# Six tiles of a masked-attention layer: probabilities split in rows on GpSimd and turned by DMA transposes instead of TensorE

### Which function is being tuned?

```python
def layer0(x, edges, a, qw, qb, kw, kb, vw, vb, pw, pb):      # edges are 0 or 1 in this case's data
    src, dst, val = x @ qw.T + qb, x @ kw.T + kb, x @ vw.T + vb
    scores = einsum('bnd,det,bme->bnmt', src, a, dst)
    s = take_along_axis(scores, edges[..., None], axis=-1)[..., 0]
    att = softmax(leaky_relu(s, 0.2), axis=-1)
    return (att @ val) @ pw.T + pb
# layer 1: mean over neighbours; layer 2: additive attention, masked where adj == 0
def layer3(h, adj, A):
    e = leaky_relu(einsum('bid,kd,bjd->kbij', h, A, h), 0.2)
    alpha = full(adj.shape, -9e15)
    for t in range(4): alpha = where(adj == t + 1, e[t], alpha)
    return softmax(alpha) @ h
```

### Which lines change?

For tiles 0 to 5 of layer 0, GpSimd writes both fp16 parts in rows, and the SyncE queue turns each by a DMA transpose of 128x1024 fp16 directly into the operand of the product; TensorE's transposes, ScalarE's high part and VectorE's low part are gone for these tiles. Tiles 6 and 7 and layer 3 keep the old way. The operand has three buffers instead of two. ScalarE's relu goes to a tile of its own. The mask words are made in layer 2 and no longer beside layer 0, and the eight transposes of the edge codes stand behind the twelve new ones in the SyncE queue.

```diff
+CROSSED = (0, 1, 2, 3, 4, 5)
+TURNS = 3
+ROWS_KEPT = 4
...
-    for r in range(R - 2):
+    for r in range(R - 2) if all_types else ():
         beside.setdefault((r + (r > 0), "C"), []).append(("minus", r))
...
+    for t in CROSSED if not all_types else ():
+        beside.setdefault((t + 1, "B"), []).insert(0, ("cross", t))
...
-    order += [("minus", R - 2), ("minus", R - 1)]
+    order += [("minus", R - 2), ("minus", R - 1)] if all_types else []
...
     order = [("fill",) + r0, ("fill",) + c0, ("empty",) + t[0], ("empty",) + t[1], ("fill",) + c1, ("fill",) + c2]
+    order += [("minus", r) for r in range(R)]
...
-        pT = sb("pT", [P, 2, 2, R, P], F16)
+        pT = sb("pT", [P, TURNS, 2, R, P], F16)
...
+        def crossed_rows(t):
+
+            return src_hi[:, FIRST + t % ROWS_KEPT, :], src_lo[:, FIRST + t % ROWS_KEPT, :]
+
+        def relu_half(g, hf, all_types):
+
+            if all_types:
+                return probs[:, g % 2, hf * HALF:(hf + 1) * HALF]
+            return src_lo[:, FIRST + ROWS_KEPT + hf, :].bitcast(F32)
...
-                        for r in range(R) if not all_types else ():
+                        for t in CROSSED:
+                            for part, (made, rows) in enumerate(zip((crossed_hi, crossed_lo), crossed_rows(t))):
+                                if t >= TURNS:
+                                    sp.wait_ge(out_ready, t - TURNS + 1)
+                                sp.wait_ge(made, t + 1)
+                                sp.dma_start_transpose(pT[:, t % TURNS, part], rows).then_inc(crossed_in[t], 16)
+                        for r in range(R):
                             sp.wait_ge(adj_in[r], 16)
                             sp.dma_start_transpose(codeT[:, :, r * P:(r + 1) * P], code[:, r, :]
                                                    ).then_inc(adj_turned[r], 16)
...
+                        elif ev[0] == "cross":
+
+                            t = ev[1]
+                            hi, lo = crossed_rows(t)
+                            if t >= ROWS_KEPT:
+                                pool.wait_ge(crossed_in[t - ROWS_KEPT], 32)
+                            pool.wait_ge(probs_ready, t + 1)
+                            nc.gpsimd.tensor_copy(hi, probs[:, t % 2, :]).then_inc(crossed_hi, 1)
+                            pool.wait_ge(crossed_hi, t + 1)
+                            nc.gpsimd.tensor_tensor(lo, probs[:, t % 2, :], hi, ALU.subtract).then_inc(crossed_lo, 1)
...
-                        elif ev[0] == "turn":
+                        elif ev[0] == "turn" and ev[3] in turns:
...
-                            if t < R - 1:
+                            if g not in turns:
+                                pe.wait_ge(crossed_in[g], 32)
+                            elif t < R - 1:
                                 wait_pT(pe, g, 0)
                                 wait_pT(pe, g, 1)
...
                             act.wait_ge(bias_ready, g + 1)
-                            if g >= R:
-                                act.wait_ge(turned_ready, 2 * g - 2)
+                            if g >= 2 and g - 2 not in turns:
+                                act.wait_ge(crossed_lo, g - 1)
+                            elif g >= R or g >= 2 and not all_types:
+                                act.wait_ge(turned_ready, 2 * turns.index(g - 2) + 2)
...
-                        elif ev[0] == "turn":
+                        elif ev[0] == "turn" and ev[3] in turns:
                             _, layer, t, g = ev
-                            if g >= 2:
-                                act.wait_ge(out_ready, g - 1)
+                            if g >= TURNS:
+                                act.wait_ge(out_ready, g - TURNS + 1)
...
-                            else:
+                            elif g in turns:
                                 for hf in range(2):
                                     dve.wait_ge(pT_hi_done, hi_count(g, hf))
```

More of the change, by code:

```diff
@@ L352, in pT_whole @@
         def pT_whole(g):
-            return pT[:, g % 2].rearrange("p h r i -> p (h r i)").bitcast(F32).rearrange("p (r i) -> p r i", r=R)
+            return pT[:, g % TURNS].rearrange("p h r i -> p (h r i)").bitcast(F32).rearrange("p (r i) -> p r i", r=R)
         def out_bank(t):
@@ L384, in four_graph_layers @@
         adj_turned = [sem(f"adj_turned{r}") for r in range(R)]
+        crossed_in = [sem(f"crossed_in{t}") for t in CROSSED]
+        crossed_hi, crossed_lo = sem("crossed_hi"), sem("crossed_lo")
         const_set = sem("const_set")
@@ L403, in one_pass @@
             rstds = [ev[1:] for ev in order if ev[0] == "rstd"]
+            turns = [ev[3] for ev in order if ev[0] == "turn" and (all_types or ev[3] not in CROSSED)]
             act_norms, dve_norms = [[ev[1:4] for ev in order if ev[0] == "norm" and ev[4] == engine]
@@ L544, in hi_count @@
             def hi_count(g, hf):
-                return 2 * (g - R if all_types and g >= R else g) + hf + 1
+                return 2 * (g - R if all_types and g >= R else turns.index(g)) + hf + 1
             def wait_pT(engine, g, hf):
                 if not all_types:
-                    engine.wait_ge(pT_dve, 2 * g + hf + 1)
+                    engine.wait_ge(pT_dve, 2 * turns.index(g) + hf + 1)
                 elif R <= g < 2 * R:
@@ L971, in _ @@
                                 mm.then_inc(dots_ready, 1)
-                        elif ev[0] == "turn":
+                        elif ev[0] == "turn" and ev[3] in turns:
                             _, layer, t, g = ev
                             pe.wait_ge(probs_ready, g + 1)
-                            if g == 0 and not all_types:
+                            if turns.index(g) == 0 and not all_types:
                                 pe.wait_ge(fold_lo, 2)
                             for hf in range(2):
-                                if g >= 1:
-                                    wait_pT(pe, g - 1, hf)
+                                if turns.index(g) >= 1:
+                                    wait_pT(pe, turns[turns.index(g) - 1], hf)
                                 if t == 0:
@@ L1008, in _ @@
                                         pe.wait_ge(pT_hi_done, hi_count(g, c // 4))
-                                    nc.tensor.matmul(to, pT_hi[:, g % 2, c, :], val_hi[:, c, :],
+                                    nc.tensor.matmul(to, pT_hi[:, g % TURNS, c, :], val_hi[:, c, :],
                                                      start=c == 0, stop=False)
-                                    nc.tensor.matmul(to, pT_hi[:, g % 2, c, :], val_lo[:, c, :],
+                                    nc.tensor.matmul(to, pT_hi[:, g % TURNS, c, :], val_lo[:, c, :],
                                                      start=False, stop=False)
@@ L1015, in _ @@
                                         wait_pT(pe, g, c // 4)
-                                    mm = nc.tensor.matmul(to, pT_lo[:, g % 2, c, :], val_hi[:, c, :],
+                                    mm = nc.tensor.matmul(to, pT_lo[:, g % TURNS, c, :], val_hi[:, c, :],
                                                           start=False, stop=c == R - 1)
@@ L1026, in _ @@
                                 else:
-                                    mm = three(to, (pT_hi[:, g % 2, c, :], pT_lo[:, g % 2, c, :]),
+                                    mm = three(to, (pT_hi[:, g % TURNS, c, :], pT_lo[:, g % TURNS, c, :]),
                                                (val_hi[:, c, :], val_lo[:, c, :]), c == 0, c == R - 1)
@@ L1136, in _ @@
                             act.wait_ge(picked, (2 * t + hf + 1) * (types - 1))
-                            if hf == 0 and g >= 2:
+                            if hf == 0 and g >= 2 and all_types:
                                 act.wait_ge(turned_ready, 2 * g - 2)
-                            nc.scalar.activation(probs[:, g % 2, hf * HALF:(hf + 1) * HALF], scores[:, 2 * hf, :],
-                                                 ACT.Relu, scale=4.0).then_inc(relu0, 1)
+                            nc.scalar.activation(relu_half(g, hf, all_types), scores[:, 2 * hf, :], ACT.Relu, scale=4.0
+                                                 ).then_inc(relu0, 1)
                         elif ev[0] == "front0" and ev[1] == 2:
@@ L1228, in _ @@
                                 for hf in range(2):
-                                    act.wait_ge(turned_ready, 2 * g + hf + 1)
-                                    nc.scalar.activation(pT_hi[:, g % 2, 4 * hf:4 * hf + 4, :],
+                                    act.wait_ge(turned_ready, 2 * turns.index(g) + hf + 1)
+                                    nc.scalar.activation(pT_hi[:, g % TURNS, 4 * hf:4 * hf + 4, :],
                                                          turned[:, hf, :].rearrange("p (j i) -> p j i", i=P),
@@ L1260, in leaky_half @@
                     dve.wait_ge(relu0, h + 1)
```

(12 more changed lines are left out.)

### What does the profiler show before the change?

The page is one execution under the profiler, slowest core; times in us unless marked ns, Lnnn a source line. Parts: engine busy times, 40 slices in busy tenths (PEclk is TensorE's granted clock), DMA queues, the critical chain, the costliest instruction groups (busy, mean ns, idle before and its releaser), DMA issues.

```text
span 144.6 us, 3320 instructions; the slowest of 8 cores (142.5 to 144.6 us)
## 1 busy us (share of the span) xinstructions
PE 126.1 (87%) x1193; PEld 100.2 (69%) x1193; DVE 112.9 (78%) x344; ACT 99.4 (69%) x194; POOL 52.3 (36%) x75
## 2 busy tenths in 40 slices
PE   5859999899997998989997849999489789999690
PEld 5734557475864767959996749999374467777690
DVE  0774799899889899883889659999757589878860
ACT  3146388978878576899785299940836997887830
POOL 2588035799500000552375000002580275652000
PEclk9995999999999999999999999999879999999999
DMA  4889999998000000000000000000000000002011
GB/s 97 191 167 129 131 160 168 136 211 167 0 0 0 0 5 0 0 9 0 5 0 0 5 0 0 0 7 2 0 0 0 0 5 0 0 5 73 0 39 43
DMA packets 12194, 6.33 MB, mean 44 GB/s; under 512 B 8720, under 2 KB 10896, under 8 KB 12176
## 3 DMA queue, kind: packets, MB, share of 16 engines
q1 hardware_dynamic: 11024, 4.00, 15.7%
q0 software_dynamic: 1152, 2.10, 9.9%
HBM read 5.57 MB, written 0.52 MB: 42 GB/s over the span
## 4 chain that ended last, share of the span: by engine, by line
PE 52%; DVE 21%; issue 9%; ACT 8%; DMA 3%; POOL 2%; SPq 0%; DVEq 0%; POOLq 0%; ACTq 0%
PE turned L986 7%; PE scores L558 5%; PE scores L560 4%; PE scores L559 4%; PE out_ps L558 3%; DMA xs<-in_x 3%; PE out_ps L560 3%; PE out_ps L559 3%; DVE z L1517 3%; DVE stats L1313 2%; DVE scores L1437 2%; DVE weighed_late L1517 2%; ACT probs L1214 2%; PE scores L970 2%; PE scores L966 1%
## 5 line engine op out<-in xcount | busy, mean ns | idle before, releaser
L612 POOL TENSOR_TENSOR rstd<-var_eps,minus_half 128x4 f32<-128x4 f32 (+2 forms) x12 | 9.9, 829 | 46.8 <-DVE minus_mean L1320 46.7
L1580 DVE TENSOR_TENSOR pT<-turned,pT 128x512 f16<-128x512 f32 x32 | 20.5, 682 | 3.7 <-ACT pT L1230 3.6
L1230 ACT ACTIVATE pT<-turned 128x512 f16<-128x512 f32 x32 | 17.4, 597 | 3.9 <-PE turned L986 3.9
L558 PE MATMUL out_ps<-val_hi,pT 128*128 128x128 f16 x112 | 19.5, 219 | 0.5 <-DVE xs L1594 0.5
L560 PE MATMUL out_ps<-val_hi,pT 128*128 128x128 f16 x112 | 19.5, 219 | 0.0
L559 PE MATMUL out_ps<-val_lo,pT 128*128 128x128 f16 x112 | 19.5, 219 | 0.0
L986 PE MATMUL turned<-ident,probs 128*128 128x128 f32 x128 | 17.0, 275 | 2.7 <-ACT probs L1214 1.6
L1214 ACT ACTIVATE probs<-z,exp_bias 128x1024 f32<-128x1024 f32 x16 | 18.5, 1155 | 0.0
L986 PEld LDWEIGHTS turned<-ident,probs 128*128 128x128 f32 x128 | 14.1, 141 | 5.1 <-ACT probs L1214 4.1
L1080 ACT ACTIVATE hn<-xs,norm_bias,rstd 128x128 f32<-128x128 f32 x20 | 8.3, 483 | 12.3 <-POOL norm_bias L619 12.3
L697 POOL TENSOR_TENSOR z<-z,minus 128x1024 f32<-128x1024 f32 x5 | 10.7, 2134 | 11.6 <-ACT z L1191 11.6
(11 more groups left out here) (272 smaller groups left out, 330.3 us busy)
## 6 DMA issues: line engine op xcount, KB each, us to landing
code<-in_adj POOLq DMA_DIRECT2D x8, 256.0 KB, 9.2
xs<-in_x SPq DMA_DIRECT2D x2, 256.0 KB, 3.8
w_later<-in_later SPq DMA_DIRECT2D x1, 384.0 KB, 7.3
w_early<-in_early SPq DMA_DIRECT2D x1, 256.0 KB, 5.6
out_x<-xs SPq DMA_DIRECT2D x1, 256.0 KB, 2.3
w_early<-in_early SPq DMA_DIRECT2D x1, 195.5 KB, 5.9
codeT<-code SPq DMA_TRANSPOSE x8, 3.6
out_x<-xs SPq DMA_DIRECT2D x1, 128.0 KB, 1.8
```

The costliest lines, as they stand in the source:

```text
L558: nc.tensor.matmul(psum, lhs[0], rhs[0], start=start, stop=False)
L612: ins = nc.gpsimd.tensor_tensor(rstd[:, b:e], var_eps[:, b:e], minus_half[:, b:e], ALU.pow)
L1230: nc.scalar.activation(pT_hi[:, g % 2, 4 * hf:4 * hf + 4, :], turned[:, hf, :].rearrange("p (j i) -> p j i", i=P), ACT.Copy).then_inc(pT_h ...
L1580: nc.vector.tensor_tensor(pT_lo[:, g % 2, 4 * hf:4 * hf + 4, :], turned[:, hf, :].rearrange("p (j i) -> p j i", i=P), pT_hi[:, g % 2, 4 * ...
```

### What were the times without the change?

| | |
|---|---|
| time, median of 3 runs (lowest to highest) | 146.84 us (145.89 to 147.79) |
| profiled execution: its time / span of its slowest core | 146.44 us / 144.6 us |
| spans of the 8 cores | 142.5 to 144.6 us |
| busy share of that span: TensorE, VectorE, ScalarE, GpSimd | 87%, 78%, 69%, 36% |
| 26 to 32 us: TensorE, VectorE, ScalarE, GpSimd busy of 6.00 us | 5.31, 5.37, 5.02, 5.47 us |
| 44 to 50 us: the same | 5.03, 5.44, 3.56, 0.00 us |
| starts of the eight exponentials of layer 0 | 20.03, 24.41, 28.81, 34.25, 40.19, 45.08, 50.95, 55.76 us |
| DMA share, 30 to 36 us / 38 to 50 us | near 1 / 0 |

### Faster or slower?

The kernel now needs 0.68% more time.

| | before | after |
|---|---|---|
| time, median of 20 runs | 145.78 us | 146.82 us |
| ratio after to before | | 1.0068, interval 1.0037 to 1.0099 |
| span of the slowest core of the profiled execution | 144.6 us | 144.0 us |
| busy share: TensorE, VectorE, ScalarE, GpSimd | 87, 78, 69, 36% | 82, 75, 65, 50% |

The kernel became slower by 0.7%, about 1.0 us, though TensorE and VectorE have less to do.

The account below looks back on a forecast made before the run. In layer 0 TensorE and VectorE were taken as nearly full, the chain mostly through TensorE, then the loop setting the pace. Four tiles times 0.9 us gave a 3.6 us gain and 143.3 us, range 140.8 to 147.2 us.

Parts of the forecast that it names:

- The mask products: Mask words move to where GpSimd has room; nothing was counted for them.
- The gain of layer 0: Layer 0: four tiles times 0.9 us leave 3.6 us, the first two tiles' gain being eaten by a wait.
- The edge-code transposes: SyncE queue: they move to where the queue has room; nothing was counted for them.
- about 0.9 us for each of four tiles: Layer 0: 0.87 us of transposes per tile leaves the chain; only about 0.9 us is credited, as the loop then sets the pace.
- the chain of waits: Layer 0: it runs mostly through TensorE, turning included; the change takes 0.87 us of transposes per tile off it.
- the loop of scores, pick, relu and leaky step: Layer 0: sets the pace once the transposes are gone, limiting the credit to about 0.9 us per tile.
- GpSimd's and the queue's durations: Layer 0, per tile: GpSimd about 3.5 us, landing 3.4 us later, queue 2 x 1.33 us; products should not wait in steady state.
- the danger I had named as the strongest: Layer 0: products wait for GpSimd and the landing on every tile; at 1 us per tile a loss, about 148 us.
- The first product's wait for the value splits: Start of layer 0: first product, near 31 us before, waits to about 33 us, eating the gain of the first two tiles.

### Why was the prediction wrong?

I forecast 143.3 us, a gain of 3.6 us on the 146.84 us that three runs had shown; the kernel became slower, 146.82 us against 145.78 us of 20 runs each. The range held the time, the direction was wrong. Two steps failed. The mask products, which I counted at nothing, cost 1.61 us in layer 2 and turned a gain into a loss. The gain of layer 0, which I put at 3.6 us, was 1.35 us; this is the larger part of the distance to the forecast.

**Main cause of the loss: I moved the mask words to where GpSimd has room and counted nothing for them.** This step failed. GpSimd had room in layer 2, VectorE had not: layer 2 went from 21.31 to 22.92 us. With the masks put into gaps of layers 0 and 1 and the rest of the change kept, layer 2 took 21.31 us and the kernel 0.9934 of the time before; with the masks alone moved, it took 1.013. A VectorE scaling of 128x128 elements of 0.28 us took 1.08 us beside a mask product, an addition on a single column took 0.69 instead of 0.16 us, a product 1.19 instead of 0.74 us. That is not a slowdown by a ratio but a wait for the other engine's instruction: the addition on one column started at 81.81 us, 0.36 us into a mask product, and both ended at 82.50 us. It goes both ways: a mask product that started at 83.70 us, beside a VectorE product of 83.56 us, took 1.51 instead of 1.04 us. The Trainium skill, page "SBUF — State Buffer", section "Who interferes with whom", says that VectorE and GpSimd share one port pair, for which a VectorE instruction contends when it works in a two-port mode, or when it has two inputs in SBUF and GpSimd's instruction reads SBUF; in the two-port mode the first to issue holds the pair for its whole instruction. These traces agree, with the pairs of durations above. In the loop of layer 0 VectorE's picks and leaky steps take the scores from PSUM, and there the masks cost nothing: with them gone from it layer 0 stayed at 37.63 us. The edge-code transposes, which I had also counted at nothing, did cost nothing: with them last in the queue and the masks in the gaps, layer 2 took its old 21.31 us.

**I credited about 0.9 us for each of four tiles, 3.6 us in all.** The right sign, mis-sized: layer 0 gained 1.35 us. With the splits and the DMA transposes of six tiles left out altogether, it gained 1.87 us; the loop does not go faster. I had read the chain of waits as running mostly through TensorE, turning included. It ran through the transposes of only three of the six tiles: those at 38.68 us and these two.

```profile
22.96 0.88 PE turned L986 x8
...
49.44 0.88 PE turned L986 x8
```

And I had named the loop of scores, pick, relu and leaky step as the next limit but had not added up its period. The chain of waits of the kernel after shows it, in a step where no queries are made:

```profile
46.63 0.68 DVE z L1300
...
47.34 0.14 issue
47.47 0.38 PE scores L577
...
50.01 0.23 PE scores L579
...
50.26 0.71 DVE scores L1476
```

VectorE does its two picks before its two leaky steps, so the first half's scores of the next tile wait for the second half's pick and the first leaky step. The circle is 0.14 us, the scores of both halves 2.77 us, the pick 0.71 and the leaky step 0.68 us: 4.3 us. In it TensorE has a hole of about 1.5 us (pick, leaky step and the 0.14 us). A product takes 1.34 us of TensorE's time and the transposes 0.88 us, as TensorE's timeline of the kernel before shows in one step:

```profile
45.33 0.39 PE L558 MATMUL scores<-dst_hi,src_hi 128*128 128x512 f16 x1 [0.97 <-DVE src_lo L1369]
...
47.93 0.22 PE L558 MATMUL out_ps<-val_hi,pT 128*128 128x128 f16 x1
...
49.27 1.04 PE L986 MATMUL turned<-ident,probs 128*128 128x128 f32 x8
50.15 0.38 PE L558 MATMUL scores<-dst_hi,src_hi 128*128 128x512 f16 x1
```

Either of the two fits into the hole, both do not, and such a step lost only what stuck out. From the first matmul of one tile's scores to that of the next, in TensorE's timeline of the slowest core, in us:

| what TensorE does besides the scores and, before, the transposes | before | after | after, value splits put first |
|---|---|---|---|
| makes the values | 4.81 | 4.34 | 4.34 |
| nothing | 4.31 | 4.38 | 4.37 |
| query matmuls and the first product, then waits for the queries | 5.93 | 6.45 | 5.94 |
| product and query matmuls | 5.47 | 4.58 | 4.59 |
| product, then waits for the queries | 5.94 | 5.95 | 5.94 |
| product | 4.82 | 4.24 | 4.25 |

Only the fourth step gained the 0.9 us that I had credited to each: TensorE had no idle time in it, before or after. The last was as full before, but there the circle sets the time after. The 6.45 us hold the wait for the value splits, of which more below. In the two steps that wait for queries nothing was gained, for the transposes had stood in that hole: before, TensorE still waited 0.97 us for the queries behind them. The chain of the kernel after, in such a step:

```profile
40.08 0.71 DVE scores L1476
...
40.80 0.61 ACT src_lo L1176
...
41.47 0.58 issue
...
42.30 0.88 DVE src_lo L1408 x2
...
43.23 0.39 PE scores L577
```

The queries' low part (`src_lo` on VectorE) stands behind the picks and leaky steps of the tile before, so it is late however little TensorE has to do. A chain names what ended last, not what would have ended next: just behind the transposes came these two waits.

**GpSimd's and the queue's durations** held: 1.04 and 2.13 us per tile (I had 3.5 us together), 3.3 us to land. Products did not wait for them. With GpSimd's value splits put first and the rest of the change kept, layer 0 was as long as without any turning, 35.76 us, so the danger I had named as the strongest did not come about.

**The first product's wait for the value splits** was foreseen: it started at 31.35 us, after 1.7 us. I had charged it with the gain of two tiles, 1.8 us; it cost 0.52 us, for with it gone TensorE met a second wait of 1.1 us, for queries.

**What is left.** The stretches give +0.3 us, the measured ratio +1.0 us (0.5 to 1.4 us). A time is that of the slowest of eight cores, about 1.8 us above its span, and some cores run some microseconds at a lower clock. In the runs that the ratios use, a mean granted clock under 0.98 was found on 9 of 216 cores before, 3 of 88 with the masks elsewhere, but 20 of 152 in the kernel after and 7 of 48 with only the masks moved; the kernels with no turning and with the values first, whose masks are in layer 2 too, show 11 of 64 and 15 of 80. Such cores were 1.6 to 2.4 us longer than the others (0.1 us in the kernel with the masks elsewhere). The slowest core's median span went from 143.9 to 144.8 us, the others' from 143.1 to 143.5 us. The lower clock is only a part of this: in runs without any such core the slowest core's median is 143.7 us before (19 runs) and 144.4 us after (6 runs). Why the clock falls more often there was not isolated, and the rest of the difference stays open.

### What carries over to other kernels?

Before work is moved to an engine that idles in a stretch, look at what VectorE does there: beside GpSimd work that reads SBUF, some of its short SBUF instructions wait until a whole GpSimd instruction is done (0.16 us became 0.69 us), and on a path of short steps that costs more than the busy table says. Before a gain is credited for work taken off the chain, add up the circle that remains (here 4.3 us of steps of 4.3 to 5.9 us) and what else is waited for in the step, and credit only the difference. One change that does two things is worth splitting at once: here one part gave 0.7% and the other took 1.3%.

### What did the runs show of the hardware?

- A VectorE addition on 128x1 elements took 0.69 us instead of 0.16 us beside one of GpSimd's products of 128x1024 fp16 and ended with it. The two of these products that met VectorE's products of 128x512 took 1.51 and 1.36 us instead of 1.04 us. Both sides lost. Not every short VectorE instruction waits: one on a single column with a scalar operand, at 81.56 us and so 0.11 us into such a product, kept its 0.21 us.
- DMA transposes of 128x1024 fp16 from SBUF to SBUF took 1.23 us to issue and 3.3 us to land in the median of twelve (at most 5.3 us). They cost layer 0 nothing that could be measured: with the value splits put first it took 35.76 us, and as much with GpSimd's splits and these transposes left out.
- The granted clock falls in single cores near the start of layer 3. Core 7 of the kernel with the masks elsewhere, in stretches of 3 us (columns: TensorE, its loads, VectorE, ScalarE and GpSimd busy; granted clock; DMA share; GB/s):

```profile
97.00:100.00 3.00, 1.09 (x10) 0.89 (x9) 2.79 (x15) 1.70 (x5) 2.02 (x4) 1.00 0.01 3
100.00:103.00 3.00, 2.84 (x16) 2.64 (x17) 2.06 (x9) 2.47 (x6) 2.29 (x3) 0.69 0.02 5
103.00:106.00 3.00, 2.31 (x9) 1.33 (x9) 1.72 (x4) 0.39 (x1) 2.20 (x5) 0.50 0.00 0
```

TensorE was busy for 1.09 of 3.00 us, then its clock was 0.69 on average and 0.50, the lower of its two levels (1.2 GHz), in the next stretch. Layer 3 up to its last exponential took 36.34 us on this core against 34.6 us on most others of the run. What decides it is not shown: core 4 of the same run had TensorE busy for 1.18 of the first 3.00 us and kept a clock of 1.00 in all three stretches.
